# A graph network with a mixture of experts: the experts' matmuls spread over 39 of the 41 rounds of graph 2's edges

## What was changed

The experts' steps are dealt out evenly over the slots of the first 39 rounds in place of all 41. The slots of the last two rounds, like those of the two draining passes, hold none. The number and order of the steps are the same. `SECT[0]` is 41, `CH` 4 and `PRE2` 8.

```diff
         ffn_steps = list(ffn_order())
-        NFILL2 = 4 * CH * SECT[0]
+        NFILL2 = 4 * CH * (SECT[0] - 2)
         taken = [PRE2 + n * (len(ffn_steps) - PRE2) // NFILL2 for n in range(NFILL2 + 1)]
-        taken += [len(ffn_steps)] * (2 * 4 * CH)
+        taken += [len(ffn_steps)] * (4 * 4 * CH)
```

## The computation

```python
# graph 2: gates                                   # M nodes, edges src -> dst, plus loops
h = (x_flat @ W_gat).reshape(M, HEADS, NUM_EXPERTS)
e = leaky_relu(a_src[src] + a_dst[dst], 0.2)
alpha = softmax of e over the edges of each dst
agg = segment_sum(h[src] * alpha, dst) + b_gat
scores = _layernorm(agg, ln_gamma, ln_beta).reshape(M, HEADS, NUM_EXPERTS).mean(1)
topk_s, topk_i = top_k(scores, 2)
w = softmax(topk_s)
for ei in range(4):                                # experts
    g = where(topk_i == ei, w, 0.0).sum(-1)
    hh = gelu(x @ W1[ei] + b1[ei])
    out = out + g[..., None] * (hh @ W2[ei] + b2[ei])
```

## Where the time went without the edit

| | |
|---|---|
| time, median of 3 runs | 2497.04 us (2492.59 to 2499.4) |
| the profiled execution's own time | 2495.96 us |
| its span in the profile | 2494.2 us |
| PE (TensorE) busy | 2080.9 us, 83% |
| DVE (VectorE) busy | 1941.2 us, 78% |
| POOL (GpSimd) busy | 1692.5 us, 68% |
| ACT (ScalarE) busy | 866.8 us, 35% |
| mean granted TensorE clock | 0.935 |
| first and last of the messages' steps of graph 2 (L2345) | 1576.8 us, 2386.2 us |

### One profiled run, no edit

One profiled execution on the slowest core, in us unless ns is written; L12 is line 12 of the kernel. 1 busy time (PEld: TensorE's weight loads), 2 busy tenths in 40 slices (PEclk: granted clock), 3 DMA queues, 4 the chain that ended last, 5 costly groups with the idle time before them and its releaser, 6 DMA issues.

```text
span 2494.2 us, 39576 instructions
## 1 busy us (share of the span) xinstructions
PE 2080.9 (83%) x10922; PEld 1330.5 (53%) x11008; DVE 1941.2 (78%) x5445; ACT 866.8 (35%) x2058; POOL 1692.5 (68%) x1826
## 2 busy tenths in 40 slices
PE   0966787789999989999987687999999899999916
PEld 0634444555655555565555465666555555555515
DVE  7688999899999999999996984565555555555558
ACT  6631111123333323333321663444433333443313
POOL 0466777777777777777775654777777777777700
PEclk9988999799999989999998886999999999999958
DMA  5344444444444444544446101323222322222259
GB/s 163 112 136 109 128 128 117 124 126 124 120 124 128 119 120 123 124 120 123 120 122 194 42 5 25 77 73 96 64 68 69 85 70 72 71 69 69 64 182 347
DMA packets 162661, 271.27 MB, mean 109 GB/s; under 512 B 43110, under 2 KB 82852, under 8 KB 162436
## 3 DMA queue, kind: packets, MB, share of 16 engines
q0 software_dynamic: 63680, 130.71, 22.8%
q1 hardware_dynamic: 98756, 137.90, 17.0%
HBM read 227.65 MB, written 40.84 MB: 108 GB/s over the span
## 4 chain that ended last, share of the span: by engine, by line
PE 51%; DVE 21%; issue 13%; POOL 10%; DVEq 2%; DMA 2%; ACT 1%; SPq 0%; ACTq 0%; POOLq 0%
PE pb L1290 11%; PE pb L1194 8%; PE pb L1208 8%; PE pb L1179 7%; POOL tab L669 3%; PE pb L1303 3%; POOL early L669 3%; POOL dl L669 2%; PE pb L1180 2%; DVE x_sb L2230 2%; PE pb L1171 2%; DVE big L1530 2%; PE pb L1086 2%; PE pb L1277 1%; DVE Gb L1566 1%
## 5 line engine op out<-in xcount | busy, mean ns | idle before, releaser
L735 POOL DMA_INDIRECT Gb<-table,idx x592 | 630.3, 1065 | 214.0 <-issue 166.7
L1208 PE MATMUL pb<-Gb,early 128*128 128x256 f32 x1568 | 396.7, 397 | 48.1 <-DVE idx L2302 48.1
L1290 PE MATMUL pb<-Gb,Sall 128*128 128x264 f32 x1184 | 387.3, 428 | 45.1 <-DVE big L1530 45.0
L1194 PE MATMUL pb<-big,Gb 128*128 128x512 f32 (+1 forms) x832 | 414.8, 614 | 9.8 <-DVE acc L1687 8.6
L2230 DVE TENSOR_SCALAR x_sb<-iota,x_sb 128x610 bf16<-128x610 f16 x1024 | 411.4, 442 | 0.0
L735 POOL DMA_INDIRECT early<-table,idx x288 | 308.0, 1069 | 90.3 <-issue 81.4
L1208 PEld LDWEIGHTS pb<-Gb,early 128*128 128x128 f32 x1568 | 289.4, 194 | 136.0 <-DVE idx L2302 60.6
L1179 PE MATMUL pb<-x_sb 128*128 128x512 bf16 x938 | 324.9, 380 | 2.2 <-DVE x_sb L2230 1.1
L813 ACT ACTIVATE x_sb<-pb 128x512 f16<-128x512 f32 x256 | 152.9, 597 | 409.5 <-PE pb L1171 409.5
L669 POOL DMA_INDIRECT dl<-table,idx x224 | 221.4, 988 | 88.2 <-issue 84.5
L823 ACT ACTIVATE early<-pb,b1c 128x512 f32<-128x512 f32 (+1 forms) x208 | 137.8, 663 | 397.8 <-PE pb L1194 397.4
(11 more groups left out here) (444 smaller groups left out, 3404.2 us busy)
## 6 DMA issues: line engine op xcount, KB each, us to landing
Sall<-dlT SPq DMA_DIRECT2D x192, 256.0 KB, 3.5
Y<-idx SPq DMA_DIRECT2D x96, 256.0 KB
big<-Y SPq DMA_DIRECT2D x16, 1024.0 KB, 11.0
x_sb<-in_x_dram SPq DMA_DIRECT2D x8, 1536.0 KB, 13.1
Gb<-table,idx POOLq DMA_INDIRECT x592
early<-table,idx POOLq DMA_INDIRECT x496
out_dram<-x_sb SPq DMA_DIRECT2D x24, 256.0 KB
Gb<-in_L_ffn_W_dram SPq DMA_DIRECT2D x8, 512.0 KB, 6.5
```

Source lines behind the costliest of these rows:

```text
L735: g.indirect_dma_start(out=G1[i % 3][:, k, :], out_offset=None, in_=g1.table, in_offset=bass.IndirectOffsetOnAxis(ap=g1.idx[:, c:c + 1], a ...
L1194: t = pe.matmul(pbank[b][:, 0:nt * 128], W1s[:, w, k, f * 128:f * 128 + 128], xT[:, t0:t0 + nt, k * 128:k * 128 + 128], start=k == 0, stop ...
L1208: t = pe.matmul(pbank[b][:, 0:D], hh[:, bi % 2, f, j * 128:j * 128 + 128], W2s[:, w, f, :], start=f == 0, stop=f == 3)
L1290: t = pe.matmul(sbank[m % 3][:, 0:g1.R], S1[:, i % 2, k, :], G1[(i - 2) % 3][:, k, :], start=k % 2 == 0, stop=k % 2 == 1)
```

## Timing with the edit

The edit hardly moved the run time (-0.14%).

| | before, run beside it | after |
|---|---|---|
| median | 2495.08 us (2491.5 to 2500.44) | 2491.31 us (2487.79 to 2497.42) |
| ratio | | 0.9986, 95% interval 0.998 to 0.9992 |
| span of the profiled execution | 2494.2 us | 2488.9 us |
| mean granted TensorE clock | 0.935 | 0.930 |

The change gives 3.8 us by the medians, 2 to 5 us by the interval: a small gain, and real.

What follows compares the result with a forecast made beforehand. The prediction took GpSimd's gathers to bound graph 2's rounds, left the rounds' time unchanged, and summed two small terms, a shorter gap and DMA sharing, to about -2 us: 2495 us, range 2486 to 2506.

Steps and rivals of the forecast that it cites:

- The two small terms of that sum: Around graph 2's end: 2 to 3 us less gap ahead of the scores, 1 to 2 us more from loads sharing the DMA.
- gathers set the rounds: Graph 2's rounds: bound by GpSimd's gathers, 16 of them needing about 20 us a round, not by TensorE or VectorE.
- the added work goes into VectorE's wait for gathers: The 39 fuller rounds: 0.9 us more experts' work each fits inside VectorE's wait of 6 us, keeping GpSimd's pace.
- the danger: Fuller rounds: TensorE becomes the bound at a lowered clock, about +18 us, 2514 us; chance of slower 0.18.
- the last two rounds gain nothing of themselves: Graph 2's last two rounds: they lose their experts' work but wait for gathers as well, so they gain nothing.
- the earlier loads of `Y` bring nothing to the output phase: First ten loads, some 30 to 40 us earlier: they were early enough already, and later loads still run at DMA's pace.
- the idle stretch ahead of the scores loses 2 to 3 us: Gap of 6.12 us ahead of the scores: it stood while Y was being loaded and may lose 2 to 3 us.
- the earlier loads cost the last gathers 1 to 2 us: Graph 2's last gathers: the earlier loads of Y now share the DMA with them, which may cost 1 to 2 us.

## Afterwards

### Why the prediction was right in the time, and where a step missed

The change ran the experts' steps of graph 2's loop in 39 of 41 rounds, and the kernel went from 2495.08 to 2491.31 us, ratio 0.9986 (0.998 to 0.9992). The forecast was 2495 us within 2486 to 2506, made from the 2497.04 us known then, with a sum of about -2 us and a chance of 0.62 for the same time. The two small terms of that sum, a gain of 2 to 3 us and a cost of 1 to 2 us, add up to between -2 and 0 us, so -2 was its favourable end.

**Main cause.** The largest part of the gain that the experiments could switch on and off is VectorE's fetch of its next code, 2.6 us on the chain that ends last. When VectorE leaves the loop it jumps over the code of the tail rounds (further rounds of edges that this input does not need), and sits idle until two packets of instructions have come. Before, ten loads of `Y` (about 10 MB) filled the DMA at that moment (396 GB/s), and the idle stretch was 6.12 us; now they are over by then (5 GB/s), and it is 3.48 us. Holding the loads back in the changed kernel, so that they ran during the jump again, restored 6.03 us; holding them until after the jump in the kernel before cut the stretch to 3.37 us with no step of the experts moved. So the cause of the shorter stretch is shown, in eight traces.

That it makes up the gain in time is less sure. Holding the loads in the changed kernel took the ratio to 0.9996 (0.9987 to 1.0005), 2.5 us above 0.9986 and 1.7 us above a second measurement of the changed kernel, 0.9989 (0.998 to 0.9998). With the steps in 36 rounds the same holding cost 1.5 us. All three differences have the right sign, and none is clear of its interval. The two profiled executions differ by 5.3 us: 3.3 less before graph 2's first gather, 1.0 less in its gathers, 2.9 less from the last gather to the scores (2.6 of it the fetch), and 2.0 more from the scores to the end. The fetch fits the measured 3.8 us in size, but other parts are about as large and cancel only in part.

The idle stretch at the jump is what the Trainium skill, "Runtime: NRT & Kernel Launch", Instruction fetch mechanics, describes: a taken branch whose target is not in the window already held forces a DMA fetch of the target before execution goes on. This case's traces agree in that instruction packets arrive in the stretch: 3 to 4 us after its start under load, and within about 1.1 us without. The Trainium skill, "DMA: Bandwidth & Descriptors", Queues, rings and completion order, says that a DMA engine takes turns between its queues by whole packets; the delay would fit that, but no run here shows how the turns were taken.

**That gathers set the rounds: right.** 656 gathers took 843.0 us from first to last start before and 841.9 us after, while each of the 39 rounds had 0.9 us more of the experts' work. A round of them came every 20.6 us, where the prediction had about 20.

**That the added work goes into VectorE's wait for gathers: right, in size too.** 39 times 0.9 us is 35 us; VectorE's wait for gathers fell from 195.3 to 163.8 us, by 31.5 us. But the room was understated. It was put at VectorE's 6 us a round, and the danger was put at TensorE becoming the bound. With the steps in 36 rounds, 2.4 us more in each, the wait fell to 12.3 us in all, VectorE's rounds ran at 20.71 us, behind GpSimd's pace (20.5 us, from 838.9 us for its 656 gathers), and the kernel still did not slow: 0.9975 (0.9964 to 0.9986). GpSimd works up to three rounds ahead, so 36 slightly slow rounds only use up its lead, and the rounds without experts' steps give it back at 13 to 15 us each.

**That the last two rounds gain nothing of themselves: right.** Their gathers, first to last start, took 40.1 us before and 39.6 us after, and from the last gather's use to the last sum added it is 25.5 us before (2381.35 to 2406.83) and 25.3 us after (2376.87 to 2402.2).

**That the earlier loads of `Y` bring nothing to the output phase (the final mixing): right, but the end got longer.** They start 47 us earlier (2384.3 to 2337.3), more than the 30 to 40 us forecast, and the first output step still comes 15.8 us after the scores begin, as before (2413.14 to 2428.97; 2405.88 to 2421.71). But from the scores to the end of the span it is 83.0 us against 81.1, a part that the prediction left unchanged. All four kernels with 39 or 40 rounds had 82.8 to 83.6 us there, also the one with its loads held back, and the two with 36 rounds 81.9 and 80.6. Why is open, and so is whether the earlier loads are part of it.

**That the idle stretch ahead of the scores loses 2 to 3 us: right**, it lost 2.6 us.

**That the earlier loads cost the last gathers 1 to 2 us: this step missed.** The last gather took 5.0 us from its start to its use before and 4.8 us after, because the loads came earlier than forecast and were over before it started at 2372.0: the queue that carries them filled 91% of the DMA engines' time from 2368 to 2369 us, 40% and 5% in the next two microseconds, and nothing in the one after. They did lie over the gathers of the round before, whose last one took 5.4 us to its use (2351.53 to 2356.95) against 2.5 us before (2356.05 to 2358.58). Nothing was lost by that: VectorE still waited 6.6 us for the last round's gathers. With the term at 0 the sum is -2.6 us. The cost itself exists: with the steps in 40 rounds the loads lay over the last gather and it took 7.6 us, 2.6 us more than before.

**What stays open.** How the 3.8 us divide is not settled. The kernels with 40 rounds (0.9988, though its trace gave back at the gather what it won at the fetch) and with 36 rounds and held loads (0.9981, with the long stretch) were faster than the fetch explains. That the last rounds run faster without experts' steps explains little of it: the gathers of the last two were 1.0 us shorter with 40 rounds and at most 0.5 us with 39, and with 36 those of the last five were not shorter. With 36 rounds all 656 gathers took 838.9 and 838.7 us, against 843.0 before, and the difference lies in the first 36 rounds, which hold the steps: 55 and 54 of their 576 gathers took over 1.05 us, against 78 before. Why fewer were long was not found. The kernel before with only its loads held back had 69 of them, and 840.2 us for all gathers, so more than half of the difference can be chance.

### What to carry to other kernels

When a change moves work off the end of a loop, look not only at the critical engine's work but at what the freed transfers will stand in front of: here the same ten loads cost 2.6 us if they lay over the last gather, 2.6 us if they lay over a jump's fetch of code, and neither if they fell between. An idle stretch for which the profile names no releaser, just after a branch, is worth one look at the DMA queues for instruction packets. Room in a pipeline whose producer runs ahead is counted over the whole loop, its lead included, not round by round. And before a gain of 3.8 us is put down to one stretch, all parts of the two traces are added up: here the last part grew by 2.0 us while the stretch shrank by 2.6.

### What the runs showed of the hardware

- VectorE sat idle for 3.35 to 3.48 us at its jump out of the loop with an empty DMA and for 6.03 to 6.12 us with one at full share and 396 GB/s, although the two instruction packets themselves take about the same share of the engines' time (1.2% of 6.0 us and 2.5% of 3.4 us).
- With a full DMA (share 0.98) the last gather took 7.6 us from its start to its use, against 4.5 to 5.0 us in the six traces where no load of `Y` lay over it, and 5.4 us with 36 rounds, where the end of the loads did (26% of the engines' time).
- TensorE showed a granted clock of 1.00 (the level of 2.4 GHz) in all six windows of 100 us between 1640 and 2240 us with 36 rounds, where it was busy for 98.6 to 100 us of each, and 0.95 to 1.00 in the kernel before, where it was busy for 88 to 98 us of each. More work per round cost no clock.
